# Identity products on TensorE ahead of layer 0's first products

**Profile.** How to read it: one execution, slowest core, us unless ns; L and a number is a source line. 1 busy time by engine, 2 the same in 40 slices (tenths; PEclk the granted TensorE clock), 3 DMA queues, 4 the chain that set the end, 5 groups by cost and what they waited for, 6 DMA issues and landing times. The chain is left out here.

```text
span 244.7 us, 5133 instructions; the slowest of 8 cores (241.3 to 244.7 us)
## 1 busy us (share of the span) xinstructions
PE 213.7 (87%) x2060; PEld 188.8 (77%) x2060; DVE 145.6 (60%) x292; ACT 131.0 (54%) x245; POOL 115.2 (47%) x84
## 2 busy tenths in 40 slices
PE   0399999998999999999999998999777898675895
PEld 0269887897999999799889997588655676563895
DVE  0569757636673855764678743343395869974251
ACT  2249947366956564746584563785275034721440
POOL 4243999933647149953762748330810178011000
PEclk9999999999999999999999999999997999999599
DMA  6986856289985423562252222000000000000001
GB/s 130 309 270 183 314 190 191 72 279 333 273 218 182 150 86 107 192 220 87 83 179 86 90 86 86 3 0 0 4 0 3 0 3 0 5 3 0 3 0 43
DMA packets 9598, 27.28 MB, mean 112 GB/s; under 512 B 1667, under 2 KB 2917, under 8 KB 9318
## 3 DMA queue, kind: packets, MB, share of 16 engines
q1 hardware_dynamic: 9142, 26.34, 33.7%
q10 hardware_dynamic: 432, 0.61, 1.0%
HBM read 26.67 MB, written 0.28 MB: 110 GB/s over the span
## 5 line engine op out<-in xcount | busy, mean ns | idle before, releaser
L318 POOL TENSOR_TENSOR g_w_lo<-g_w_raw,g_w_hi 128x1024 fp32r<-128x1024 f32 x35 | 83.8, 2410 | 53.3 <-ACT g_w_hi L602 53.3
L602 ACT ACTIVATE g_w_hi<-g_w_raw 128x1024 fp32r<-128x1024 f32 x40 | 41.6, 1065 | 2.8 <-PE psum L393 1.9
L410 PE MATMUL psum<-g_w_hi,first_ot_hi 128*128 128x256 f32 x80 | 23.4, 293 | 0.0
L410 PE MATMUL psum<-g_w_hi,first_ot_lo 128*128 128x256 f32 x80 | 22.5, 281 | 0.0
L410 PE MATMUL psum<-g_w_lo,first_ot_hi 128*128 128x256 f32 x80 | 22.5, 281 | 0.0
L869 DVE SCALAR_TENSOR_TENSOR first_ot_lo<-psum,g_cols,first_ot_hi 128x256 fp32r<-128x256 f32 x32 | 13.4, 477 | 7.8 <-ACT first_ot_hi L721 7.8
L626 ACT ACTIVATE first_q_sb<-psum,g_cols 128x256 f32<-128x256 f32 x32 | 13.2, 477 | 8.9 <-PE psum L380 8.9
L380 PE MATMUL psum<-first_feat_hi,g_w_hi 128*128 128x256 f32 x80 | 16.7, 290 | 0.5 <-ACT first_act_raw L636 0.5
L380 PE MATMUL psum<-first_feat_hi,g_w_lo 128*128 128x256 f32 x80 | 16.0, 281 | 0.0
L380 PE MATMUL psum<-first_feat_lo,g_w_hi 128*128 128x256 f32 x80 | 15.9, 280 | 0.0
L478 PE MATMUL psum<-first_pt,g_values_place 128*128 128x128 f32 x128 | 15.9, 277 | 0.0
(11 more groups left out here) (217 smaller groups left out, 542.6 us busy)
## 6 DMA issues: line engine op xcount, KB each, us to landing
g_w_raw<-in_stream SPq DMA_DIRECT2D x40, 512.0 KB, 4.2
first_v_spread<-v_rows SPq DMA_DIRECT2D x2, 1024.0 KB, 6.9
g_wq<-in_wq SPq DMA_DIRECT2D x2, 256.0 KB
g_wo<-in_wo SPq DMA_DIRECT2D x2, 256.0 KB
g_x_res<-in_x_tok SPq DMA_DIRECT2D x1, 256.0 KB, 5.8
first_ctx_tok<-in_ctx_tok ACTq DMA_DIRECT2D x1, 256.0 KB, 6.0
g_ctx_f<-in_ctx_f ACTq DMA_DIRECT2D x1, 256.0 KB, 7.8
first_w<-in_w SPq DMA_DIRECT2D x1, 256.0 KB, 7.6
```

The lines of the kernel that those rows point to most:

```text
L318: pool.tensor_tensor(lo, G.w_raw[:, n % RAW_RING, :], hi.bitcast(F32), ALU.subtract).then_inc(G.low_by_pool, 1)
L410: mm = pe.matmul(o_ps[:, p, :], x, w, start=False, stop=final)
L602: act.activation(halves(n)[0], G.w_raw[:, n % RAW_RING, :], ACT.Copy).then_inc(G.w_high, 1)
```

**Old kernel.**

- time, median of 3 runs: 246.13 us (246.12 to 246.66)
- profiled execution: 246.24 us, its span 244.7 us on core 3, the slowest
- spans of the cores 0 to 7: 242.5, 241.4, 241.4, 244.7, 243.8, 241.3, 242.6, 242.6 us
- TensorE busy: 213.7 us, 87% of the span
- VectorE, ScalarE, GpSimd busy: 145.6, 131.0, 115.2 us
- granted clock of TensorE, 0 to 225 us by the stretches read: 1.00
- the same, 225 to 230 us and 230 to 235 us: 0.66 and 0.65
- DMA share, 8 to 16 us: 0.90 to 1.08 of the 16 engines

**Computes.**

```python
def _inorm(x):
    m = jnp.mean(x, axis=-1, keepdims=True)
    v = jnp.var(x, axis=-1, keepdims=True)
    return (x - m) * jax.lax.rsqrt(v + EPS)

def _conv1x1(W, b, x):
    return jnp.einsum('oc,bct->bot', W, x) + b[None, :, None]
# x_c = x, x_s = ctx; Wn, Wm, Wl, Wo are 64x64 with biases bn, bm, bl, bo
# layer 0: scores from Wn*inorm(x_c) and Wm*inorm(x_s), softmax, values Wl*x_s, then Wo and the residual
# layer 1: two cross attentions (16 heads of 128) and an MLP, layer 2: grouped attention, layer 3: attention and an MLP
```

**Modification.** TensorE multiplies the identity with itself, 128x128 in float32, 17 times before its first step, and 4 times between the product of layer 0's weights and the first mix. The results go to `fill_ps[1]`, from which nothing reads them.

```diff
+WARMING, WARMING_GAP = 17, 4
...
+                def keep_busy(count):
+
+                    for _ in range(count):
+                        pe.matmul(fill_ps[1][:, 0:P], G.ident[:, :], G.ident[:, :], start=True, stop=True)
+
                 pe.wait_ge(ident_step, 2)
+                keep_busy(WARMING)
                 for step in STEPS:
...
                     if kind == "l0_weights":
                         l0_weights()
+                        keep_busy(WARMING_GAP)
                     if kind == "l0_mix":
                         l0_mix(n)
```

**Predicted.** Where the change acts, the prediction took TensorE's own pace as the bound, at about half speed in the mixes. Mixes falling from 3.78 to about 2.0 us gave 246.1 - 1.8 = 244.3, 244.4 us with filler losses, range 243.4 to 246.2.

**Outcome.** The kernel now needs 0.83% less time.

| | before | changed |
|---|---|---|
| time, median of 6 runs, side by side | 246.39 us (245.83 to 265.69) | 244.22 us (243.57 to 245.18) |
| ratio to before, 95% interval | | 0.9917 (0.9889 to 0.9946) |
| profiled execution, span of its slowest core | 246.24 us, 244.7 us | 243.57 us, 241.9 us |
| mean span of the 8 cores, profiled execution | 242.54 us | 240.55 us |

The account below looks back on a forecast made before the run.

Parts of the forecast that it names:

- the mixes would take about 2.0 us: Layer 0's mixes on TensorE: their eight records were to take about 2.0 us instead of 3.78 us.
- the 0.28 us a record: Late in the kernel: four records of the mixes' shape take 1.13 us, against 0.47 us each in the mixes.
- The 1.0 us for the four products in the gap: Between weight product and mixes: four products at 0.13 us a record, about 1.0 us, fitting before the normed input.
- the 0.26 us: First weight product: two records would take 0.26 us at the later pace, against 0.77 us before.
- both of the forecast's cases: End of the 17 front products: just before the weights land at 8.86 us, or near 7 us if the clock rises halfway.
- All of it moves earlier by 1.8 us, the operands being there: Work behind the mixes, up to the first keys product at 17.20 us: all starts 1.8 us earlier, its operands ready.
- the chain that the forecast named: Behind the mixes: VectorE moves the second mix and makes two remainders, on which the first keys product starts at 17.20 us.
- the saving reaches the end: After the first keys product: TensorE is nearly gapless, so the 1.8 us saved carries through to the kernel's end.
- none of the added products is on the slowest core's path: Front and gap products: none delays the slowest core, whose inputs come late; a little is lost on early-input cores.
- The way to the other side: Idle 2 us before the weights: clock falls again, gap products push mixes back 0.5 us, 246.6 us; chance of slower 0.05.

**Why the prediction was right, and where a step of it missed.**

**The main cause.** The first float32 products, above all those of the mixes (layer 0's projections), ran at half pace because TensorE had been idle, and the 17 identity products take over that slow time while TensorE waits for its inputs anyway. Before, the eight records of the mixes took 3.78 us on all eight cores; after, 1.89 to 1.99 us on all eight, in a repetition too.

With the 17 at the front alone the kernel took 244.1 us (ratio 0.9936, 0.9917 to 0.9955), and 245.76 against 246.59 us in four executions on another chip. With the 4 right ahead of the mixes alone it took 246.2 us (0.9965, 0.9935 to 0.9996), and with 9 at the front and the 4 it took 246.4 us (0.9977, 0.9952 to 1.0002). These intervals overlap in part with the changed kernel's in the repetition (0.9947, 0.9931 to 0.9964), so the mixes tell these kernels apart more clearly than the times do: they took 2.38 to 3.78 us with the 4 alone, and 1.89 to 1.99 us on 15 of 16 cores with the 17 alone.

The records of the granted clock say 1.00 in both kernels there. Of the two levels, 1.2 and 2.4 GHz, the pace of 0.47 us a record is read as that of the lower, and 0.25 us as that of the higher, by their ratio of 1.9. From the same start at 1.52 us the pace doubles near 4.2 us on four cores, at 5 to 6 us on two and after 7 us on two. The Trainium skill, "TensorE: Matmul & The Clock Gate", Part 1, says that the clock gate follows how busy TensorE has recently been, and that the moment of the change varies, as the monitor behind it runs freely and isn't reset when a kernel starts. The trace agrees that it varies, but over these cores by more than the 0.5 us either way that the Trainium skill gives there from run to run. The caveats of the Trainium skill in the same part say that the clock events of a trace have been seen to be unreliable; the 1.00 beside a halved pace fits that.

**The forecast of 244.4 us, 1.8 us less, came close:** 244.22 us. The gain was 2.2 us between medians and 2.0 us by the ratio, and in the repetition 1.2 us (245.84 to 244.62 us) and 1.3 us.

**That the mixes would take about 2.0 us held,** though the 0.28 us a record that the forecast read late in the kernel would give 2.3 us for eight. The 1.0 us for the four products in the gap, between the weight product and the mixes, held too (1.06 us). The weight product's two records went from 0.77 to 0.39 to 0.49 us, not to the 0.26 us that was read from a run of eight. The 17 products ended at 7.0 to 8.4 us, as both of the forecast's cases had it.

**"All of it moves earlier by 1.8 us, the operands being there" is the step that missed in its parts.** It was said of the work from the mixes to the first of the large projections, the keys product. Means over the eight cores of the two profiled executions:

| | before | after | difference |
|---|---|---|---|
| start of the mixes | 9.42 us | 9.32 us | -0.10 |
| the mixes | 3.78 | 1.96 | -1.82 |
| from their end to the first scores product | -0.07 | 0.58 | +0.65 |
| the scores | 2.57 | 2.00 | -0.57 |
| from their end to the first keys product | 0.19 | 0.19 | 0.00 |
| start of the keys | 15.88 | 14.05 | -1.83 |

(The overlap of 0.07 us is one of modelled ends.) ScalarE wasn't ready to move the mixed rows that much earlier: it had the first weight block's rounding ahead of them, which on the slowest core waited for a DMA until 10.67 us, and 0.65 us of the gain turned into a wait for it. The forecast had no such wait. It also left out that the scores still ran partly at the lower pace before and would gain 0.57 us. The two errors nearly cancel, and that the total came out is in part luck.

The repetition shows another course. Its means are 9.44 us for the start of the mixes, 1.98 us for them, 0.61 us from their end to the scores, 2.00 us for the scores and 0.55 us to the keys product, which starts at 14.58 us. On four of its cores the scores came right behind the mixes, and the keys then waited 0.94 us for VectorE's remainder of the weight block. That is the chain that the forecast named, and a piece of it got longer. VectorE's work ahead of that remainder, the remainders of ctx, took 1.15 or 1.16 us on these four cores, each time with a GpSimd instruction of 0.54 to 0.61 us beside it, and 0.88 or 0.89 us on the other four. Before, one core of eight had that overlap, with 1.14 us, and the others 0.89 to 0.94 us. Faster mixes move VectorE's work into GpSimd's; that the overlap is the cause was not tested.

**That the saving reaches the end held.** From the first keys product to the end of the span a core took 226.66 us in the mean before and 226.50 after; the keys product began 1.83 us earlier, and the mean span fell by 1.99 us. In the repetition that stretch took 226.41 us, and its keys product began 1.30 us earlier than in the trace of before, which is about the gain measured there.

**That none of the added products is on the slowest core's path held; on other cores they cost something.** On two cores whose 17 products ran long, to 8.43 and 8.37 us, the gap's four were followed by the mixes without an idle time, at 9.38 and 9.32 us, though their normed inputs were ready at 8.52 and 8.54 us. The input and the mixes of the first, core 5:

```profile
8.11 0.41 DVE L784 TENSOR_SCALAR g_normed<-first_ctx_tok,first_mv,first_rstd 128x256 f32<-128x256 f32 x1
...
9.38 1.89 PE L490 MATMUL psum<-g_normed,first_w 128*128 128x256 f32 x8
```

Over eight cores that is a delay of 0.2 us in the mean. The table hides it, as the inputs of that execution were ready 0.3 us earlier than those of before. These cores weren't pushed behind the others: their keys products began at 13.88 and 14.09 us.

**The way to the other side that was named, a fall of the level in the idle time, exists but was rare with 17 products.** In the changed kernel the idle time ahead of the weights was at most 0.80 us and in the gap 1.18 us, and none of 16 core executions fell. With the 17 alone one core of 16 fell after 1.87 us, while two with 2.50 us didn't. With 9 products, where TensorE idled up to 3.3 us ahead of the weights, six of eight cores had mixes of 2.36 to 3.78 us, and the gain was no longer clear of noise (ratio 0.9977, 0.9952 to 1.0002). The length of the last idle time alone doesn't decide it: two of the six had the weight product at the higher pace and fell over an idle of only 0.93 and 1.04 us, while with 17 products a core kept the level over 2.50 us. What does decide it stays open.

**What stays open:** why the gain by the ratios was 2.0 us once and 1.3 us the other time. The start of the keys product accounts for 0.5 us of that in the two profiled executions, but no trace of the kernel before was taken beside the repetition. The clock near the end, below, scatters the times by more than that difference.

**What to carry to other kernels.**

When an engine has to wait for its first loads, compare the time of its first instructions with that of the same shape later, not with the recorded clock: a pace of half shows what work ahead of them could buy. Such filler must last until the latest core has risen and the inputs are near, not for a mean time; 9 products, of 4.2 us at most, gave no gain clear of noise here, 17 the whole. Filler that outlasts the inputs costs in turn, here 0.8 us at the start of the mixes on two of eight cores. What the filler frees is bounded by the next in line, so look at what else the engine that takes the results has ahead of them, here a rounding that waited for a DMA.

**What the runs showed that was not expected.**

The granted clock moves the end of a core by more than the change does. From the first keys product to the end, cores of one execution of the changed kernel took 224.5 us (mean clock 0.993), 226.1 to 226.3 us (0.979 and 0.986) or 227.3 to 227.8 us (0.972 and 0.977). The means of the cores named, and the stretches of core 4 and of core 2:

```profile
core 2: 241.9 us, clock 0.972
...
core 4: 239.1 us, clock 0.993
```

```profile
220.00:225.00 5.00, 2.08 (x9) 1.84 (x10) 1.48 (x5) 2.89 (x7) 0.74 (x2) 0.79 0.00 0
225.00:230.00 5.00, 5.00 (x40) 5.00 (x38) 2.24 (x4) 2.43 (x6) 0.00 (x0) 0.87 0.00 0
```

```profile
215.00:220.00 5.00, 3.65 (x78) 2.81 (x77) 3.13 (x5) 0.60 (x1) 0.58 (x2) 0.95 0.02 3
220.00:225.00 5.00, 2.34 (x7) 1.16 (x6) 1.59 (x6) 1.70 (x7) 0.74 (x2) 0.50 0.00 0
225.00:230.00 5.00, 4.63 (x22) 4.63 (x23) 1.07 (x4) 2.08 (x3) 0.00 (x0) 0.53 0.00 0
```

With the lower level counted as half of the clock, the first spends (0.21 + 0.13) x 5 x 2 = 3.4 us and the second (0.05 + 0.50 + 0.47) x 5 x 2 = 10.2 us. TensorE was busy for about 2 of the 5 us from 220 us on, where the level is low, and fully or nearly so from 225 us on, in the last MLP, where the low level costs time. In four of the six executions of the changed kernel the slowest core had a mean clock of 0.972 or 0.977, in the others 0.979 and 0.986, so the long stretch mostly sets the time of the kernel. No run tried filler there.

The inputs also land at times that differ by 2 us and more: layer 0's weights at 6.43 to 8.86 us over the cores of the kernel before, and at 6.20 to 9.03 us with 9 products at the front.
